# Sum + LayerNorm kernel: the last four units are used for one half of the last block's rows, then for the other

### What does this kernel compute?

```python
bw  = sign(weight)
ba  = maximum(sign(x), 0)
out = relu(adj @ (ba @ bw.T))
y   = x + out
result = (y - mean(y)) / sqrt(var(y) + 1e-5)     # per row
```

### Which lines change?

For the last four units of the last block the accumulators of the block are left alone. Banks 0, 1 and 4, 5 take the sums of these units for rows 0 to 255 and then for rows 256 to 511, with products of 256 columns. ScalarE meanwhile copies the main sums to `relu` without applying the ReLU. VectorE adds a half's sums to that copy. TensorE transposes a half back to rows; for the first half it does so after the second unit of the second pass. The ReLU is then taken in the instruction that adds x. Each half has its statistics counted by itself.

```diff
--- before.py
+++ after.py
@@ -39,6 +39,9 @@
     STEP_BUFS = 2
     BACK_AT = 4
+    TAIL = 4
+    HALF = MB // 2
     PIECES = [(NBLK - 1, range(0, MT // 2)), (NBLK, range(MT // 2, MT))]
@@ -103,6 +106,8 @@
         acc = [[ps[:, (2 * h + a) * BANK:(2 * h + a + 1) * BANK] for a in range(DH)] for h in range(2)]
         back = ps[:, 6 * BANK:8 * BANK].rearrange("p (m d) -> p m d", m=MT)
         turned_v = ps[:, 4 * BANK:6 * BANK]
+        tail = [[ps[:, b * BANK:b * BANK + HALF] for b in banks] for banks in ((0, 1), (4, 5))]
         ps_xw = ps[:, 2 * BANK:4 * BANK].rearrange("p (k d) -> p k d", k=GK)
         ps_xT = [ps[:, b * BANK:(b + 1) * BANK].bitcast(bf16).rearrange("p (k a n) -> p k a n", k=GK, a=DH)
@@ -134,6 +139,9 @@
         v_los_made = sem("v_los_made")
         units_used = sem("units_used")
         first_halves = sem("first_halves")
+        tail_sums = sem("tail_sums")
+        mains_copied = sem("mains_copied")
+        sums_joined = sem("sums_joined")
         relus_made = sem("relus_made")
         relus_turned = sem("relus_turned")
         sums_made = sem("sums_made")
@@ -322,12 +330,17 @@
                         cast(g + 2)
                 else:
                     ending(n // UB - 1, n % UB)
-            make_relu(NBLK - 1)
-            for n, ms in PIECES:
-                make_std(n, slice(ms[0], ms[-1] + 1))
+            act.wait_ge(relus_turned, (NBLK - 1) * MT)
+            act.wait_ge(units_used, UNITS - TAIL)
+            for a in range(DH):
+                act.activation(relu[:, a], acc[(NBLK - 1) % 2][a], ACT.Copy).then_inc(mains_copied, 1)
             n, ms = PIECES[0]
+            make_std(n, slice(ms[0], ms[-1] + 1))
             for m in ms:
                 normalise(n, m, m == ms[-1])
+            n, ms = PIECES[1]
+            make_std(n, slice(ms[0], ms[-1] + 1))
         @block.vector
         def _(dve):
@@ -435,19 +448,37 @@
                 if n >= UB:
                     ending(n // UB - 1, n % UB)
             dve.wait_ge(rows_loaded, NBLK * 16)
-            for n, ms in PIECES:
-                dve.wait_ge(relus_turned, (NBLK - 1) * MT + ms[-1] + 1)
-                add_rows(slice(ms[0], ms[-1] + 1))
+            def count(n, ms):
                 for m in ms:
                     make_stats(n, m)
                 dve.wait_ge(stats_made, (NBLK - 1) * MT + ms[-1] + 1)
                 for m in ms:
                     last = make_mv(m)
                 last.then_inc(mvs_made, 1)
+            def join(i, a):
+                half = slice(i * HALF, (i + 1) * HALF)
+                dve.wait_ge(mains_copied, a + 1)
+                dve.wait_ge(tail_sums, i * DH + a + 1)
+                dve.tensor_tensor(relu[:, a, half], tail[i][a], relu[:, a, half], ALU.add).then_inc(sums_joined, 1)
+            def add_piece(n, ms):
+                dve.wait_ge(relus_turned, (NBLK - 1) * MT + ms[-1] + 1)
+                piece = slice(ms[0], ms[-1] + 1)
+                dve.scalar_tensor_tensor(out=rows[:, piece], in0=back[:, piece], scalar=0.0, in1=rows[:, piece],
+                                         op0=ALU.max, op1=ALU.add).then_inc(sums_made, 1)
+                count(n, ms)
+            join(0, 0)
+            join(0, 1)
             n, ms = PIECES[0]
+            add_piece(n, ms)
+            join(1, 0)
+            join(1, 1)
             make_rstd(n, slice(ms[0], ms[-1] + 1))
             make_shift(n, slice(ms[0], ms[-1] + 1))
             n, ms = PIECES[1]
+            add_piece(n, ms)
             make_rstd(n, slice(ms[0], ms[-1] + 1))
             dve.wait_ge(rstds_made, n + 1)
             for m in ms:
@@ -496,11 +527,14 @@
                     pe.wait_ge(relus_made, (b - 1) * DH)
                 pe.wait_ge(p_los_made if kinds[n] == "P" else v_los_made, ordinal(n) + 1)
+                last_step = CH * KB - 1 - (TAIL * UK if b == NBLK - 1 else 0)
                 def product(k, a, part):
                     step = u * UK + k
                     return pe.matmul(acc[b % 2][a], xw[:, step, a * P:(a + 1) * P],
                                      part[:, n % RING, k * MB:(k + 1) * MB],
-                                     start=(step == 0 and part is hi), stop=(step == CH * KB - 1 and part is lo))
+                                     start=(step == 0 and part is hi),
+                                     stop=(step == last_step and part is lo))
                 if u == UB - 1:
                     for a in range(DH):
@@ -516,6 +550,49 @@
                                 last = product(k, a, part)
                 last.then_inc(units_used, 1)
+            def use_tail():
+                for i in range(2):
+                    n0 = i * HALF
+                    for n in range(UNITS - TAIL, UNITS):
+                        if i == 0:
+                            pe.wait_ge(p_los_made if kinds[n] == "P" else v_los_made, ordinal(n) + 1)
+                        if i == 1 and n == UNITS - TAIL:
+                            pe.wait_ge(v_los_made, ordinal(UNITS - 3) + 1)
+                        def product(k, a, part):
+                            step = n % UB * UK + k
+                            return pe.matmul(tail[i][a], xw[:, step, a * P:(a + 1) * P],
+                                             part[:, n % RING, k * MB + n0:k * MB + n0 + HALF],
+                                             start=(n == UNITS - TAIL and k == 0 and part is hi),
+                                             stop=(step == CH * KB - 1 and part is lo))
+                        if n < UNITS - 1:
+                            for k in range(UK):
+                                for a in range(DH):
+                                    for part in (hi, lo):
+                                        product(k, a, part)
+                        else:
+                            for a in range(DH):
+                                for k in range(UK):
+                                    for part in (hi, lo):
+                                        last = product(k, a, part)
+                                last.then_inc(tail_sums, 1)
+                        if i == 1 and n == UNITS - TAIL + 1:
+                            turn_piece(0)
+                turn_piece(1)
+            def turn_piece(i):
+                for a in range(DH):
+                    pe.wait_ge(sums_joined, i * DH + a + 1)
+                    for m in PIECES[i][1]:
+                        last = pe.transpose(back[:, m, a * P:(a + 1) * P], relu[:, a, m * P:(m + 1) * P],
+                                            ident[:])
+                        if a == DH - 1:
+                            last.then_inc(relus_turned, 1)
             def turn_back(b):
                 if b:
@@ -532,7 +609,7 @@
             pe.wait_ge(signs_copied, 1)
             make_xw(0)
             turn_step(1)
-            for n in range(UNITS):
+            for n in range(UNITS - TAIL):
                 use_unit(n)
                 if n < UB and n % UPG == 0:
                     g = n // UPG
@@ -542,7 +619,10 @@
                         turn_step(g + 2)
                 if n >= UB and n % UB == BACK_AT:
                     turn_back(n // UB - 1)
-            turn_back(NBLK - 1)
+            pe.wait_ge(sums_made, NBLK - 1)
+            pe.wait_ge(relus_made, (NBLK - 1) * DH)
+            use_tail()
 # ---- launch: one core; inputs and outputs as the reference has them ----
```

### What does the profiler show before the change?

How to read it: one execution, slowest core, us unless ns; L and a number is a source line. 1 busy time by engine, 2 the same in 40 slices (tenths; PEclk the granted TensorE clock), 3 DMA queues, 4 the chain that set the end, 5 groups by cost and what they waited for, 6 DMA issues and landing times.

```text
span 993.5 us, 12241 instructions
## 1 busy us (share of the span) xinstructions
PE 971.5 (98%) x4484; PEld 802.0 (81%) x4484; DVE 844.5 (85%) x874; ACT 613.2 (62%) x655; POOL 842.0 (85%) x361
## 2 busy tenths in 40 slices
PE   5999999999999999999999999999999999999996
PEld 3788888888888888888888888888888888888885
DVE  4868998989888898988989898898988889898893
ACT  3777675665656566565665656566565666656562
POOL 2666998998889889898998889899888988989893
PEclk9999999999999999999999999999999999999999
DMA  9999999999999999999999999999999999999961
GB/s 281 348 337 332 325 308 334 271 315 287 330 300 289 317 286 319 291 304 311 285 311 295 325 291 296 304 299 314 293 319 297 295 290 316 314 277 329 296 194 40
DMA packets 298459, 294.67 MB, mean 297 GB/s; under 512 B 9376, under 2 KB 298400, under 8 KB 298400
## 3 DMA queue, kind: packets, MB, share of 16 engines
q1 hardware_dynamic: 157792, 155.47, 57.3%
q10 hardware_dynamic: 140608, 138.43, 49.5%
HBM read 285.47 MB, written 8.39 MB: 296 GB/s over the span
## 4 chain that ended last, share of the span: by engine, by line
PE 95%; DMA 3%; SPq 0%; DVE 0%; ACT 0%; POOL 0%; issue 0%; ACTq 0%
PE ps L501 93%; DMA x_sb<-in_x_dram 1%; PE ps L526 1%; DMA raw<-in_adj_dram 1%; PE ps L486 1%; PE ps L476 0%; POOL lo L249 0%; SPq L172 0%; DVE stats L381 0%; SPq L165 0%; DVE rows L377 0%; ACT hi L269 0%; ACT relu L278 0%; ACT rows L286 0%; DVE mv L384 0%
## 5 line engine op out<-in xcount | busy, mean ns | idle before, releaser
L249 POOL TENSOR_TENSOR lo<-turned,hi 128x1024 fp32r<-128x1024 f32 x352 | 840.9, 2411 | 134.7 <-ACT hi L269 130.6
L501 PE MATMUL ps<-hi,xw 128*128 128x512 f32 x2048 | 801.5, 391 | 3.7 <-POOL lo L249 1.9
L501 PE MATMUL ps<-lo,xw 128*128 128x512 f32 x2048 | 798.1, 390 | 0.0
L269 ACT ACTIVATE hi<-turned 128x1024 fp32r<-128x1024 f32 x352 | 373.3, 1061 | 257.1 <-PE ps L501 175.2
L501 PEld LDWEIGHTS ps<-hi,xw 128*128 128x128 f32 x2048 | 385.0, 188 | 84.5 <-ACT xw L262 3.7
L501 PEld LDWEIGHTS ps<-lo,xw 128*128 128x128 f32 x2048 | 385.1, 188 | 79.1
L369 DVE STREAM_TRANSPOSE turned<-raw 128x1024 f32<-128x1024 f32 x352 | 426.3, 1218 | 0.9 <-DMA raw<-in_adj_dram 0.9
L373 DVE TENSOR_TENSOR lo<-ps,hi 128x1024 fp32r<-128x1024 f32 x160 | 195.1, 1220 | 106.0 <-ACT hi L269 105.8
L269 ACT ACTIVATE hi<-ps 128x1024 fp32r<-128x1024 f32 x160 | 163.9, 1024 | 92.5 <-PE ps L501 76.9
L369 DVE STREAM_TRANSPOSE ps<-raw 128x1024 f32<-128x1024 f32 x160 | 194.9, 1218 | 4.1 <-DMA raw<-in_adj_dram 4.1
L286 ACT ACTIVATE rows<-rows,shift,rstd 128x256 f32<-128x256 f32 x62 | 36.2, 586 | 0.0
(11 more groups left out here) (25 smaller groups left out, 42.2 us busy)
## 6 DMA issues: line engine op xcount, KB each, us to landing
raw<-in_adj_dram ACTq DMA_DIRECT2D x254, 512.0 KB, 12.1
raw<-in_adj_dram SPq DMA_DIRECT2D x254, 512.0 KB, 11.0
rows<-in_x_dram SPq DMA_DIRECT2D x16, 512.0 KB, 10.5
out_dram<-rows SPq DMA_DIRECT2D x15, 512.0 KB, 15.8
x_sb<-in_x_dram ACTq DMA_DIRECT2D x14, 256.0 KB, 12.3
x_sb<-in_x_dram SPq DMA_DIRECT2D x14, 256.0 KB, 11.4
raw<-in_adj_dram ACTq DMA_DIRECT2D x4, 256.0 KB, 8.5
raw<-in_adj_dram SPq DMA_DIRECT2D x4, 256.0 KB, 9.0
```

The lines of the kernel that those rows point to most:

```text
L249: pool.tensor_tensor(lo[:, n % RING], turned[:, ordinal(n) % TP], hi[:, n % RING].bitcast(f32), ALU.subtract).then_inc(p_los_made, 1)
L269: act.activation(hi[:, n % RING], src, ACT.Copy).then_inc(his_made, 1)
L501: return pe.matmul(acc[b % 2][a], xw[:, step, a * P:(a + 1) * P], part[:, n % RING, k * MB:(k + 1) * MB], start=(step == 0 and part is hi) ...
```

### How fast was the old version?

| | |
|---|---|
| measured time, median of 3 | 995.71 us (995.62 to 995.8) |
| profiled execution: its own time / its span | 995.31 us / 993.5 us |
| mean granted TensorE clock | 0.998 |
| busy: TensorE | 971.5 us (98%) |
| busy: TensorE's weight loads | 802.0 us (81%) |
| busy: VectorE | 844.5 us (85%) |
| busy: GpSimd | 842.0 us (85%) |
| busy: ScalarE | 613.2 us (62%) |
| the products of line 501 on the chain that ended last | 93% of the span |

### What was expected?

TensorE was taken to bound the last block until its last product, then a serial chain. A gain of 2.35 us, against 0.7 us for half products and 0.45 us for transposes, gave -1.2 us: 994.5 us, range 993.0 to 997.2 us.

### What happened to the run time?

The kernel needs nearly the same time, 0.18% less.

Interleaved on one chip the changed kernel took 993.74 us (median of 22 runs, 993.38 to 994.64) and the kernel before 995.58 us (median of 22, 995.21 to 995.93). The ratio is 0.9982, with a 95% interval of 0.9976 to 0.9989: 1.8 us less, an interval of 1.1 to 2.4 us. The profiled execution's span is 991.9 us instead of 993.5 us.

The account below looks back on a forecast made before the run.

Parts of the forecast that it names:

- What bounds the end: Last block: TensorE limits until its last product at 984.15, then a serial chain from ReLU to two stores.
- The whole first half in front of the last product: Last block's end: the whole first piece moves ahead of the last product; second add to store stays 3.13 us.
- The second half's add: Behind the last product: joins 0.6 us and transposes 0.4 us, so the second add starts after 1.0 us, not 2.9.
- The last store: At the very end: the store no longer queues 0.45 us behind the other one.
- The half products: TensorE, last four units: 64 products of 256 columns at 0.12 to 0.13 us, 8.0 us, 0.7 us more than now.
- The transposes between the products: TensorE, last four units: four transposes between the half products cost 0.45 us.
- The way to the other side: TensorE: each weight load holds the array 0.19 us; 64 half products take 12.2 us, 4.9 us more; time 998.7 us.
- within 0.2%: Whole kernel: time within 0.2% of the kernel before, chance 0.65; faster (below 993.7 us) 0.22, slower 0.13.

### Why the prediction had the direction and the place right, and two terms mis-sized

The main cause of the measured gain of 1.84 us (995.58 to 993.74 us) is that the transposes, the add and the statistics of the last block's first half (rows 0 to 255) run before the last product ends, and that this half's store goes out 2.2 us ahead of the last one. Before, all of it stood in the serial chain behind the last product. With this work put back there, which also brings the two stores together again, and with the separate banks, half-width products, joins and fused ReLU kept, the kernel took 995.38 us, beside 995.48 us for the kernel before (interval of the ratio 0.9991 to 1.0008).

- **What bounds the end.** The forecast was that TensorE is the limit until its last product and a serial chain of the two halves of rows from there. The traces agree: the changed kernel's last product ends 0.85 us later, counted from the first product of the last four units (8.27 us for 7.42 us), and the kernel is 1.84 us faster.
- **The whole first half in front of the last product.** That was the forecast, and it holds in part. The transposes, the add and the statistics end at 985.08, before the last product's end at 985.19. The normalising starts at 986.02 and the store is issued at 987.14, both beside the second half's work. This cost nothing: from the second add to the last store's issue it is 3.09 us (986.25 to 989.34), forecast as 3.13 us.
- **The second half's add.** It was forecast to start 1.0 us behind the last product instead of 2.9 us. It starts 1.06 us behind it instead of 2.90 us, 1.84 us sooner (that this is also the gain in time is chance). Before, the first half's add came 1.23 us behind the last product (985.38 for 984.15) and the second half's add 1.67 us after it. These 1.67 us are gone from the chain. The other 0.17 us are the way from the last product to an add, 1.06 us over a join of 256 columns for 1.23 us over a ReLU of 512; no run tested that part by itself. With the first half's work put back, the second add started 2.16 us behind the last product and not 2.90 us, since the first half's sums had been joined long before and its transposes waited for nothing there: its add came 0.48 us behind the last product. The forecast also had VectorE coming from the first half just as the last product ends; it does, but it is not what sets the 1.06 us: with the first transposes one unit earlier VectorE was idle 0.71 us before the joins, the add still started 1.06 us behind, and the time was 993.65 us.
- **The last store, mis-sized.** The forecast gave 0.45 us for not being issued behind another store. The traces show 0.80 us (6.45 us to 5.65 us from the second add to the end). With the two stores issued together and all else kept, the kernel took 994.53 us, 0.8 us more. The forecast counted only the 0.45 us in which the other store is issued. What the last store loses is the other one's transfer of 256 KB, 0.8 to 0.9 us, within which that issue is hidden. The Trainium skill, "DMA: Bandwidth & Descriptors", section "Queues, rings and completion order", says that each DMA engine consumes its descriptors in ring order. This case's traces fit that, with one unbroken stretch of transfer of 1.6 us for the two stores together and two of 0.8 to 0.9 us for the stores apart. They do not single it out: at the same 330 to 370 GB/s two transfers that shared the engines would end as late.
- **The half products, mis-sized.** The forecast was 0.12 to 0.13 us each, 0.7 us more for the 64. They start every 0.120 us, the low end of that, and cost 0.41 us more than 32 whole ones (7.83 us for 7.42 us), which the kernel before with half products alone also showed (996.0 us beside 995.48 us, within the spread of its interval; the trace has the 0.41 us).
- **The transposes between the products.** They were forecast at 0.45 us and took 0.44 us.
- **The way to the other side** was that a weight load holds the array for its shown 0.19 us, at a price of 4.9 us and a time of 998.7 us. It does not: 64 products with a load each started every 0.120 us. The stated range ended at 997.2 us and so left this way's own time out, although it was named as the strongest one. The Trainium skill, "TensorE: Matmul & The Clock Gate", section "LDWEIGHTS (loading the stationary operand)", puts a load at the columns divided by 1.2, in ns. By that page a load of 128 columns is estimated at 107 ns, and the trace's spacing of 120 ns leaves room for that, though not for the 0.19 us that the profile shows as the load's duration. What a load takes by itself no run here shows.

The sum forecast was -2.35 + 0.7 + 0.45 = -1.2 us; the measured one is -1.84 - 0.80 + 0.41 + 0.44 = -1.79 us. The store was taken 0.35 us too small and the half products 0.29 us too dear. Both erred to the same side, which is why 994.5 us was forecast and 993.74 us measured. The path was right, but the gain was half as large again as its sum, and it is the wide range (993.0 to 997.2 us) that took it in. At 0.18% less the result lies inside "within 0.2%", which was given the chance 0.65, close to the edge of it.

### What carries over to other kernels?

When a kernel ends in a serial chain behind its last product, split the last stretch of the contraction by output rows, so that one part of the output finishes while the other's products still run. What this brings is the chain of the part that is hidden, and the transfer of its store. What it costs is the narrower products and the transposes put between them. Here that was 2.64 us behind the last product against 0.85 us ahead of it. Count a store at the very end with the transfer of whatever is queued ahead of it, and before speeding up the engine that looks late, look whether its last input comes later still.

### What did the runs show of the hardware that was not expected?

- Float32r products of 256 columns with a weight load for each started every 0.120 us, those of 512 columns every 0.227 us (7.42 us less the last one's 0.39 us, by 31): two half products cost 0.013 us more than a whole one, although each load is shown with 0.19 us. The shown durations of these loads overlap and were no bound on the rate.
- Two stores of 256 KB issued one behind the other ended 0.87 us later (6.52 us for 5.65 us behind the second add) than with the first one issued 2.2 us earlier, where the issue of one takes 0.45 us.
